# Three tables of edge sums in DRAM in place of four

### What is the reference?

```python
sums = segment_sum(edge_attr, src, num_segments=n)      # 53125 x 64 -> 3125 x 64
counts = segment_sum(ones, src, num_segments=n)
edge_attr_agg = sums / maximum(counts, 1.0)[:, None]
combined = concatenate([xn, edge_attr_agg, u_expanded], axis=1)
h = relu(combined @ W1 + b1)
x = x + (h @ W2 + b2) + attention(xn)
x = x + experts(layernorm(x))                           # top 2 of 8
```

### What was edited?

The adds rotate over three tables: column j goes to table j % 3 and waits for column j - 3. Three tables are zeroed, read back and added up. ScalarE's copy of group g waits for the add of column 4g - 26, where it waited for that of column 4g - 25.

```diff
+    NT = 3
...
-        tables = [nc.dram_tensor(f"edge_sums{k}", (TROWS, TW), fp32, kind="Internal").ap() for k in range(G4)]
+        tables = [nc.dram_tensor(f"edge_sums{k}", (TROWS, TW), fp32, kind="Internal").ap() for k in range(NT)]
...
-            for k in range(G4):
+            for k in range(NT):
                 sp.dma_start(tables[k].rearrange("(p r) f -> p (r f)", p=128), zero_rows).then_inc(tables_zeroed[k], 16)
...
-            for k in range(G4):
-                sp.wait_ge(added[k], 16 * NGR)
+            for k in range(NT):
+                sp.wait_ge(added[k], 16 * len(range(k, ETS, NT)))
                 if k == 1:
                     sp.wait_ge(edges_kept, 1)
                 for a, z in PARTS:
...
                     j = g * G4 + k
-                    if g == 0:
-                        pool.wait_ge(tables_zeroed[k], 16)
-                    wait(pool, added[k], 16 * g)
-                    pool.indirect_dma_start(out=tables[k], out_offset=bass.IndirectOffsetOnAxis(ap=addr[:, j:j + 1], axis=0),
-                                            in_=sums[:, j % OR, :], in_offset=None, compute_op=ALU.add).then_inc(added[k], 16)
+                    if j < NT:
+                        pool.wait_ge(tables_zeroed[j], 16)
+                    wait(pool, added[j % NT], 16 * (j // NT))
+                    pool.indirect_dma_start(out=tables[j % NT], out_offset=bass.IndirectOffsetOnAxis(ap=addr[:, j:j + 1], axis=0),
+                                            in_=sums[:, j % OR, :], in_offset=None, compute_op=ALU.add).then_inc(added[j % NT], 16)
...
                 act.wait_ge(dedup_ps, summed(g))
-                wait(act, added[G4 - 1], 16 * (g - OR // G4 + 2))
+                last_out = g * G4 - OR + G4 - 1 + NT
+                if last_out >= G4 + NT - 1:
+                    act.wait_ge(added[last_out % NT], 16 * (last_out // NT + 1))
...
             v.wait_ge(tables_back[0], 32)
-            for k in range(1, G4 - 1):
+            for k in range(1, NT - 1):
                 add_table(k)
...
-            add_table(G4 - 1)
+            add_table(NT - 1)
```

More of the change, by code:

```diff
@@ L265, in gps_layer @@
         dve_step = sem("dve_step")
-        tables_zeroed = [sem(f"tables_zeroed{k}") for k in range(G4)]
+        tables_zeroed = [sem(f"tables_zeroed{k}") for k in range(NT)]
         zero_ready = sem("zero_ready")
@@ L278, in gps_layer @@
         addr_ready = sem("addr_ready")
-        added = [sem(f"added{k}") for k in range(G4)]
-        tables_back = [sem(f"tables_back{k}") for k in range(G4)]
+        added = [sem(f"added{k}") for k in range(NT)]
+        tables_back = [sem(f"tables_back{k}") for k in range(NT)]
         mean_ready = sem("mean_ready")
@@ L578, in _ @@
             load_hpre(1, 1, 0)
-            sp.wait_ge(tables_back[G4 - 1], 32)
+            sp.wait_ge(tables_back[NT - 1], 32)
             for k in range(KC):
```

### What does the profiler show before the change?

One profiled execution on the slowest core, in us unless ns is written; L12 is line 12 of the kernel. 1 busy time (PEld: TensorE's weight loads), 2 busy tenths in 40 slices (PEclk: granted clock), 3 DMA queues, 4 the chain that ended last, 5 costly groups with the idle time before them and its releaser, 6 DMA issues.

```text
span 1106.2 us, 20568 instructions
## 1 busy us (share of the span) xinstructions
PE 939.9 (85%) x6826; PEld 702.0 (63%) x6826; DVE 716.9 (65%) x2105; ACT 397.3 (36%) x1043; POOL 758.2 (69%) x554
## 2 busy tenths in 40 slices
PE   4899999898799999999999998979498873599950
PEld 2445444444688888888888787845287762599940
DVE  4699997768756676666666657646666456355535
ACT  3334524221343443434434343300144332366630
POOL 5688888888888888888888888887303236744430
PEclk8799998889899999999999999989699685799985
DMA  9975554544455556556556545433933223344449
GB/s 329 221 151 80 80 95 65 80 75 65 51 90 99 90 82 116 84 86 106 82 77 112 99 53 99 51 32 54 269 102 104 77 72 122 97 130 130 131 119 277
DMA packets 149519, 119.86 MB, mean 108 GB/s; under 512 B 119041, under 2 KB 138885, under 8 KB 145704
## 3 DMA queue, kind: packets, MB, share of 16 engines
q0 software_dynamic: 62688, 29.27, 24.5%
q1 hardware_dynamic: 81006, 76.42, 24.2%
q10 hardware_dynamic: 5722, 12.86, 3.6%
HBM read 74.19 MB, written 45.38 MB: 108 GB/s over the span
## 4 chain that ended last, share of the span: by engine, by line
PE 59%; POOL 12%; DVE 9%; DMA 7%; issue 7%; another core or an unknown queue 2%; SPq 1%; ACT 1%; ACTq 0%; POOLq 0%; DVEq 0%
POOL edge_sums L704 11%; PE ps L1122 8%; PE ps L1150 8%; PE ps L1016 7%; PE ps L1336 5%; PE ps L1347 4%; PE ps L1131 4%; PE ps L1042 4%; PE ps L1261 3%; DMA edge_sums<-sums,addr 3%; PE ps L1056 2%; DMA r2t<-expert_outputs 2%; PE ps L1154 2%; PE ps L1186 2%
## 5 line engine op out<-in xcount | busy, mean ns | idle before, releaser
L704 POOL DMA_INDIRECT edge_sums<-sums,addr x400 | 621.5, 1554 | 142.7 <-issue 116.1
L866 ACT ACTIVATE r<-ps 128x500 f32<-128x500 f32 (+1 forms) x225 | 126.2, 585 | 118.9 <-PE ps L1122 76.9
L1016 PE MATMUL ps<-edges,same 128*128 128x65 f32 x800 | 114.0, 288 | 25.4 <-DVE same L1391 11.6
L1016 PEld LDWEIGHTS ps<-edges,same 128*128 128x128 f32 x800 | 102.5, 200 | 44.3 <-issue 34.2
L1391 DVE SCALAR_TENSOR_TENSOR same<-srow,src_f,below 128x128 f32<-128x128 int32 x400 | 114.2, 348 | 5.7 <-DMA srow<-in_src_row 4.4
L763 ACT ACTIVATE sums<-ps 128x260 f32<-128x260 f32 x100 | 38.9, 391 | 215.2 <-PE ps L1016 140.5
L1500 DVE TENSOR_TENSOR r2t<-ps,r 125x2048 f32<-125x2048 f32 x50 | 113.2, 2264 | 0.1
L1150 PE MATMUL ps<-r 128*64 128x125 f32 x1600 | 109.4, 279 | 0.0
L1122 PE MATMUL ps<-ident,r2t 125*128 125x125 f32 x800 | 106.4, 277 | 1.4 <-DVE r2t L1500 0.9
L1442 DVE TENSOR_TENSOR r2t<-ps,r 125x3840 f32<-125x3840 f32 x25 | 103.8, 4151 | 0.0
L1056 PE MATMUL ps<-r2t,r 125*64 125x512 f32 x400 | 94.8, 610 | 1.9 <-issue 1.9
(11 more groups left out here) (251 smaller groups left out, 1530.5 us busy)
## 6 DMA issues: line engine op xcount, KB each, us to landing
srow<-in_src_row SPq DMA_DIRECT2D x25, 1024.0 KB
edges<-in_edge_attr SPq DMA_DIRECT2D x26, 512.0 KB
r<-routed_rows SPq DMA_DIRECT2D x56, 129.0 KB, 2.0
edge_sums<-sums,addr POOLq DMA_INDIRECT x400
hpre_rows<-r ACTq DMA_DIRECT2D x25, 250.0 KB
r<-hpre_rows SPq DMA_DIRECT2D x25, 250.0 KB
edge_sums<-r SPq DMA_DIRECT2D x4, 1040.0 KB, 14.2
r2t<-in_ew SPq DMA_DIRECT2D x4, 1024.0 KB, 8.3
```

The lines of the kernel that those rows point to most:

```text
L704: pool.indirect_dma_start(out=tables[k], out_offset=bass.IndirectOffsetOnAxis(ap=addr[:, j:j + 1], axis=0), in_=sums[:, j % OR, :], in_off ...
L866: act.activation(phT[0:rows, j // 2 % 2 * 2 + j % 2, :], bank(1 + j % 2, rows, 0, QC * P), ACT.Copy).then_inc(grp_ready[j % 2], 1)
L1016: m = mm(bank(b, 128, c0 + k * F, c0 + (k + 1) * F), lhsT=same[:, j % SR, :], rhs=edges[:, h, j % CH, :], start=True, stop=True)
```

### How long did it take before?

| | before |
|---|---|
| median of 3 runs | 1101.33 us |
| profiled execution, its span | 1107.89 us, 1106.2 us |
| mean granted TensorE clock | 0.909 |
| TensorE busy | 939.9 us (85%) |
| VectorE busy | 716.9 us (65%) |
| ScalarE busy | 397.3 us (36%) |
| GpSimd busy | 758.2 us (69%) |
| GpSimd from 70 to 262 us | 160.49 us in 104 instructions |
| GpSimd from 262 to 690 us | 357.12 us in 231 instructions |
| first and last start of an add | 17.1 us, 771.5 us |
| share of the adds on the chain that ended last | 11% (GpSimd), 3% (their DMA) |
| zeroing of a table, issue to landing | median 14.2 us with the readbacks |

### Faster or slower?

The edit cost 2.4% of the run time.

The kernel with three tables takes 1129.19 us (median of 8 runs, 1124.86 to 1131.57) against 1102.94 us before (8 runs, 1100.44 to 1104.99): 2.4% more, ratio 1.0238 with a 95% interval of 1.0218 to 1.0258, or 26 us. The profiled execution of after took 1132.33 us with a span of 1130.6 us, 24.4 us more than before's span of 1106.2 us.

The account below looks back on a forecast made before the run. The prediction took GpSimd's queue of 400 adds, 1.86 us apart (744 us), to bound the kernel. Its terms, 24 + 4 - 3 - 4 - 2 = about 19 us of loss, gave 1120 us, range 1102 to 1138 us.

Parts of the forecast that it names:

- The adds are a saturated queue on GpSimd: GpSimd's edge work: 400 adds 1.86 us apart, 744 us, hardly a pause, so little delay can be caught up.
- A landing next to a block's load exceeds 5.6 us, an undisturbed one doesn't: Adds' landings: two of three exceed three tables' 5.6 us, by 1.2 and 1.5 us; all stay below four tables' 7.4 us.
- 4.95 to 7.12 us: Chain of waits: three transfers took 4.95, 6.81 and 7.12 us; the 6.81 us one began near a 1 MB load.
- About 22 blocks at 1.1 us, 24 us: Edge work after the start: a block every 16 adds, about 22, each losing about 1.1 us, 24 us together.
- the mean of three landings: Loss per block: excesses over 5.6 us, with some 0.3 us to restart, average about 1.1 us over the three.
- The start loses 4 us and gets back 3 us from the zeros that are not written: First 50 us, DMA engines full: some 4 us more lost, against about 3 us for 1 MB of zeros not written.
- The tail absorbs 4 us: Tail: GpSimd's waits for ScalarE's copies, 0.5, 1.7 and 1.7 us beyond the issue time, absorb 4 us of delay.
- The slack of the attention's pass and the smaller readback give 2 us: Pass and readback: some slack adds a little, one table less to read saves little; 2 us off in the sum.

### Why was the prediction right, and where a term was off?

The main cause of the 26 us: GpSimd sends the edge sums to DRAM as 400 indirect DMAs, the adds, one every 1.86 us. An add that goes out beside SyncE's load of a block (the source rows of 16 columns, 1024 KB) mostly takes 5.6 to 7.3 us to land, 6.5 us on average over 19 of them. That is longer than the 5.6 us between an add and the third one behind it, and shorter than the 7.4 us to the fourth. With three tables an add waits until the third one ahead, which goes to the same table, has landed, so GpSimd stands still for the difference, and it had no free time to make it up. With four tables kept and only that wait moved from the fourth to the third ahead, the kernel took 1129.09 us, as with three tables (1129.19 us).

- **The adds are a saturated queue on GpSimd.** Right. Before, 400 adds of 1.55 us with 0.30 us between them ran from 17.1 to 771.5 us, and between 53 and 745 us their idle time beyond 0.30 us each summed to some 1.3 us. After, the lag of an add against before grows from 5.1 us at add 25 to 31.9 us at add 387 and never falls by more than 1.5 us on the way.

- **A landing next to a block's load exceeds 5.6 us, an undisturbed one doesn't.** Right. Adds land 3.3 us after their start with nothing beside them, and 7.0 us after it where a 1024 KB load went out 0.7 us later. (The forecast called its 4.95 to 7.12 us the time after an add's descriptors; they count from the add's start, and it used them so.) As an add starts 0.3 us after the landing that it waits for, a landing of 5.6 us already costs 0.3 us. Of the 24 waits over 0.4 us after 90 us, 19 stand 5 to 8 us behind such a load and 3 more right behind one of these. The attention's stores of 250 KB are not needed for this: none goes out between 90 and 262 us, and six of the 19 waits stand there. The two waits left over stand 3.8 and 4.7 us behind such a store.

  With these loads cut into pieces of 256 KB, three tables took 1114.0 us, 15 us less, while four tables with the same pieces took 1106.89 us, not distinguishable from before. So the blocks make about half of the loss or more. What is left is the start, and waits behind 512 KB that go out within about a microsecond, as edges (512 KB) just before a piece or as two pieces; that these pairs make the waits is read from the trace and was not tried.

  The Trainium skill, "DMA: Bandwidth & Descriptors", section "Issuing engines are not separate DMA queues", says that transfers started by different engines run on the same 16 DMA engines and interleave. The trace agrees: adds and block loads are issued by different engines and stand in different queues of the page, and still the landing goes from 3.3 us to 7.0 us beside the load.

- **About 22 blocks at 1.1 us, 24 us.** Near in sum, in part by luck. From add 25 to add 387 GpSimd's idle time beyond 0.30 us is 26.3 us after, 1.3 us before. The forecast took the mean of three landings, one of which cost nothing and two 1.5 and 1.8 us; in fact 19 of the 20 loads after 77 us held adds up, by 1.3 us each on average, so the share was too low, the price too high and the number of loads a little high. The adds lag by 26.8 us more over this stretch; the other 1.7 us are adds whose own records are a little longer (623.2 us in all after, 621.5 us before).

- **The start loses 4 us and gets back 3 us from the zeros that are not written.** This step failed, in its second half. By add 25 the adds are 5.1 us later, not 1 us. The loss is there: idle time beyond 0.30 us before adds 1 to 24 is 12.2 us after and 8.1 us before, with waits of up to 5.9 us where before the longest was 4.0 us. The gain isn't. The first add doesn't wait for the zeros but for ScalarE's copy of the first sums (9.3 us after, 8.5 us before), and started 1.0 us later than before. With four tables zeroed and the wait for the third ahead it started at 17.89 us, between the 17.10 us before and the 18.09 us after. The zeros held up only the third and fourth add before, by 1.2 us together beyond 0.30 us each; after, the fourth waits for the first add's landing instead. What does come earlier with less to zero are the source rows of the third and fourth block, which go out at 26.01 and 35.73 us after, at 28.99 and 39.46 us before; the adds got nothing of it.

- **The tail absorbs 4 us.** Right: of the 31.9 us at add 387, 28.0 us are left at the last add, 3.9 us less, since GpSimd's pauses in the tail are used up.

- **The slack of the attention's pass and the smaller readback give 2 us.** Not seen. From the start of the last add to the start of VectorE's last multiply for the mean of the edge features it is 20.9 us after (799.49 to 820.37) and 21.2 us before (771.52 to 792.67): 0.3 us. The pass gave nothing: TensorE's last products of it moved by 22.8 us, and the traces show by which way: the late adds fill the ring of sums, ScalarE's copies into it then wait for landings, 49.1 us in 11 waits between 262 and 690 us where before there were none, and TensorE waits for ScalarE.

In the two profiled spans the terms sum to 24.4 us: 5.1 at the start (forecast 1), 26.8 on to add 387 (24), -3.9 in the tail (-4), -0.3 to the mean (-2), and -3.3 from there to the end, where the change does nothing; that last part is taken as the scatter of single executions. So the start was furthest off, by 4 us, the blocks by 3 us and the part behind by 2 us, and the last part hides some of it. TensorE's mean granted clock fell from 0.909 to 0.902, but that is no rival: 28.0 us stand at GpSimd's last add already, and from the mean's last multiply to the end the clock was 0.82 before and 0.83 after.

For the reading of such a timeline: the Trainium skill, "Perfetto Trace Analysis", section "DMA Instruction — SWDGE (GPSIMD)", says that the profiled end of such a DMA is when its last descriptor is written, not when the data has moved. The trace agrees: the add's record ends after 1.55 us, and the engines that wait for it go on some 3.2 us after its start at the earliest.

### What carries over to other kernels?

When transfers rotate over n buffers and each waits for the n-th ahead, compare n times the issue period with the longest landing, not with the usual one: here three periods of 1.86 us cover the undisturbed 3.3 us amply and still cost 26 us, because about one landing in sixteen takes 5.6 to 7.3 us. Look for what makes the long ones: bulk loads that run beside small transfers, of which the size of what goes out at one time counts, so that loads in pieces are another way to shorten the wait. Here they made good 15 of the 26 us, and pieces that went out together still held up adds; with a table less the kernel stayed slower than before. And where an engine is busy from the first to the last of its transfers, as GpSimd is here, each wait adds to the end, less only what pauses it would have had later.

### What did the runs show of the hardware?

- One 1024 KB load by SyncE lengthens the landing of a 128-row indirect add from 3.3 us to between 5.6 and 7.3 us in most cases, 6.5 us on average, and once to 476.66 - 0.30 - 467.82 = 8.5 us, with four tables and the wait for the third ahead. With 512 KB and 256 KB issued together it was 6.2 us, with two loads of 256 KB 1.1 us apart 236.29 - 0.30 - 229.50 = 6.5 us.
- A block costs one wait, seldom two (3 times out of 19). After the wait at 419.54 us the next add, at 421.39 us, found its third ahead landed, though this had started 1.2 us after the block's load: the first wait had given that landing 7.0 us as well. Adds that start behind the load can also be quicker: one that started 1.2 us after the load at 138.05 us landed in 4.1 us, by the start of the copy that waited for it (143.40 - 139.27).
- Four tables with loads in pieces ran between 1099.63 and 1112.09 us, the kernel before between 1101.23 and 1108.7 us on the same chip. Why the first scatters more is not known.
